# Attention: the second head group's normalisation placed behind instead of in front of the biased add of step 4 of the next unit

## What was changed

`late` keeps the summing up of a head group, in front of the add. The normalisation gets a helper of its own, which for the preceding unit is called behind the add of the same step, still in front of the copy of the bias table. For the unit's own first head group (step 32) it stays in front of the add. Nothing is added or removed.

```diff
         def late(u, k):
             if k in SUM_AT:
                 sum_up(u, SUM_AT[k])
+
+        def norms(u, k):
             if k in NORM_AT:
                 normalise(u, NORM_AT[k])
...
                 if u > 0:
                     late(u - 1, k + STEPS)
                 late(u, k)
+                norms(u, k)
                 add(u, k)
+                if u > 0:
+                    norms(u - 1, k + STEPS)
                 if k in DVE_ODD:
                     copy_fill("odd", u * FILL + DVE_ODD[k])
...
         for k in range(STEPS, LATEST + 1):
             late(NU - 1, k)
+            norms(NU - 1, k)
             first(k)
```

## The program it belongs to

```python
scores = jnp.einsum('bhid,bhjd->bhij', q, k)
rel = jnp.einsum('bhid,pd->bhip', q, rel_key)
bias = jnp.take_along_axis(rel, rel_idx, axis=3)     # rel_idx = clip(j - i + p - 1, 0, p - 1)
logits = jnp.where(causal, (scores + bias) * scale, -jnp.inf)
attn = jax.nn.softmax(logits, axis=-1)
out = jnp.einsum('bhij,bhjd->bhid', attn, v)
```

## Baseline

| what | value |
|---|---|
| time, median of 3 runs | 731.61 us (730.8 to 731.87) |
| time of the profiled execution | 730.84 us |
| its span | 729.1 us |
| PE busy | 639.7 us, 88% |
| ACT busy | 572.0 us, 78% |
| DVE busy | 538.7 us, 74% |
| stretch of one unit, 305.1 to 354.4 us | 49.30 us, granted PE clock 1.00 |
| stretch of one unit, 354.4 to 405.2 us | 50.80 us, granted PE clock 0.97 |

### Its profile

How to read it: one execution, slowest core, us unless ns; L and a number is a source line. 1 busy time by engine, 2 the same in 40 slices (tenths; PEclk the granted TensorE clock), 3 DMA queues, 4 the chain that set the end, 5 groups by cost and what they waited for, 6 DMA issues and landing times.

```text
span 729.1 us, 18945 instructions
## 1 busy us (share of the span) xinstructions
PE 639.7 (88%) x8066; PEld 464.1 (64%) x8066; DVE 538.7 (74%) x923; ACT 572.0 (78%) x660; POOL 244.3 (34%) x175
## 2 busy tenths in 40 slices
PE   4877859999999999999999999877899898998993
PEld 2333446766766766767667667655687687786682
DVE  5898687687877786887767777866677568588546
ACT  1788788989889889898798798886577868677673
POOL 2100430640912805508209027010361531831801
PEclk9989859999999999999999999988999999999998
DMA  7478433141231521422413315140300000000001
GB/s 231 103 225 246 156 106 74 47 119 39 68 100 35 123 70 40 107 63 68 101 35 88 80 35 125 40 146 1 102 2 1 0 1 1 1 30 0 11 19 61
DMA packets 39176, 52.84 MB, mean 72 GB/s; under 512 B 5656, under 2 KB 29640, under 8 KB 36680
## 3 DMA queue, kind: packets, MB, share of 16 engines
q1 hardware_dynamic: 39088, 51.58, 26.0%
HBM read 39.00 MB, written 11.81 MB: 70 GB/s over the span
## 4 chain that ended last, share of the span: by engine, by line
PE 53%; DVE 13%; ACT 13%; issue 5%; POOL 2%; DVEq 0%; ACTq 0%; POOLq 0%
PE p_o L1138 16%; PE p_s L1113 13%; PE p_z L1812 8%; PE p_z L1815 8%; DVE probs L1239 6%; ACT probs L1356 6%; PE p_s L1047 5%; POOL hid_lo L1733 1%; DVE res L1993 1%; ACT hid_hi L1916 1%; ACT o_acc L1365 1%; ACT even_b L1060 1%; ACT odd_b L1060 1%; PE p_o L1150 1%; DVE hid_lo L2017 1%
## 5 line engine op out<-in xcount | busy, mean ns | idle before, releaser
L1113 PE MATMUL p_s<-q_sb,k_sb 96*128 96x128 bf16 (+1 forms) x1600 | 170.6, 249 | 12.3 <-ACT probs L1356 6.4
L1356 ACT ACTIVATE probs<-p_s 128x1024 f32<-128x1024 f32 x160 | 156.7, 1018 | 17.7 <-DVE p_s L1248 10.8
L1138 PE MATMUL p_o<-probs,v_sb 128*32 128x128 f32 (+1 forms) x3200 | 159.2, 330 | 7.5 <-ACT o_acc L1365 4.5
L1356 ACT ACTIVATE probs<-probs 128x1024 f32<-128x1024 f32 x128 | 133.5, 1055 | 34.9 <-DVE probs L1239 34.7
L1016 POOL TENSOR_SCALAR_AFFINE_SELECT even_b<-even_b 128x2048 f32<-128x2048 f32 x31 | 74.1, 2391 | 257.9 <-ACT even_b L1060 257.9
L1113 PEld LDWEIGHTS p_s<-q_sb,k_sb 96*128 96x128 bf16 x1600 | 112.8, 100 | 71.2 <-issue 30.4
L1239 DVE TENSOR_TENSOR probs<-p_s,even_b 128x1024 f32<-128x1024 f32 x96 | 114.9, 1218 | 17.0 <-PE p_s L1113 16.9
L1138 PEld LDWEIGHTS p_o<-probs,v_sb 128*32 128x32 f32 x3200 | 84.4, 111 | 40.7 <-issue 13.6
L1812 PE MATMUL p_z<-hid_hi,h_hi 128*128 128x512 f32 x256 | 101.9, 398 | 1.7 <-POOL hid_lo L1733 1.7
L1815 PE MATMUL p_z<-hid_lo,h_hi 128*128 128x512 f32 x256 | 101.0, 395 | 0.0
L1047 PE MATMUL p_s<-q_rows,rel_w 72*128 72x64 bf16 x2048 | 82.9, 195 | 17.2 <-DVE probs L1239 8.7
(11 more groups left out here) (184 smaller groups left out, 841.2 us busy)
## 6 DMA issues: line engine op xcount, KB each, us to landing
k_sb<-k_dram SPq DMA_DIRECT2D x48, 192.0 KB
q_sb<-q_dram SPq DMA_DIRECT2D x16, 576.0 KB
q_rows<-qr_dram SPq DMA_DIRECT2D x42, 192.0 KB
q_dram<-q_parts SPq DMA_DIRECT2D x12, 256.0 KB, 5.5
k_dram<-k_parts SPq DMA_DIRECT2D x12, 256.0 KB, 5.4
qr_dram<-q_turned SPq DMA_DIRECT2D x12, 256.0 KB, 3.9
x_all<-in_L_attn_x_dram SPq DMA_DIRECT2D x4, 512.0 KB, 4.6
every<-in_L_ffn_h_w_dram SPq DMA_DIRECT2D x2, 1024.0 KB, 8.7
```

Of the source, the lines that this page charges most:

```text
L1113: last = nc.tensor.matmul(slot[:, c:c + n * BLK], k_sb[hg][:, h * S + j * BLK:h * S + (j + 1) * BLK], ap(q_sb[hg], at, [[HG * S, KROWS], [ ...
L1138: last = nc.tensor.matmul(p_o[32 * h:32 * h + 32, at:at + blocks * BLK], v_sb[hg][:, j, h * 32:(h + 1) * 32], probs[n % PBUFS][:, h, col * ...
L1356: nc.scalar.activation(to, got, ACT.Exp, scale=SCALE).then_inc(t_exp, 1)
```

## A guess before measuring

The prediction took VectorE as the bound at a unit boundary, its total work up to the add of step 5 unchanged. A gain of 0.03 us per boundary, 0.2 us for seven, gave 731.4 us, range 729.7 to 732.9.

## Measured

New time over old: 0.9978, so close to no change.

| | before | after |
|---|---|---|
| median of 22 runs each | 731.47 us (728.48 to 732.67) | 729.65 us (728.18 to 730.62) |
| ratio after to before | | 0.9978, 95% interval 0.9969 to 0.9986 |
| profiled execution | 730.84 us | 728.18 us |
| its span | 729.1 us | 726.5 us |
| PE / ACT / DVE busy | 639.7 / 572.0 / 538.7 us | 638.6 / 571.7 / 538.7 us |

A forecast was written before the change was run, and what follows sets the result against it.

The forecast's parts named there:

- VectorE bounds the boundary between two units: At a unit boundary VectorE works without a gap up to the add of step 5, while TensorE idles 1.25 us.
- TensorE's next bias table starts near 207.75 instead of 208.45: At the boundary, taking the normalisation's 0.72 us from in front of step 4's add lets TensorE's table fill start earlier.
- the value matmuls behind it near 208.45 instead of 209.02: Behind the table fill, the value matmuls wait for the normalisation, ending near 208.4, and start 0.57 us earlier.
- That gain is lost two matmul groups later: Step 7's scores wait for VectorE's unchanged add of step 5, starting at 210.57 instead of 210.60; 0.03 us per boundary remains.
- ScalarE's exponential of step 5, which was to stay where it was: ScalarE gets step 4's exponential earlier, but step 5's still waits for the unchanged add of step 5.
- The full 0.57 us a boundary: If step 7's buffer did not gate, all seven boundaries would keep 0.57 us: 727.6 us; faster by over 0.2%: chance 0.11.
- The sum: Over seven boundaries, 0.03 us each gives 0.2 us, so 731.4 us; within 0.2% had chance 0.80.
- danger: One more TensorE unit at reduced clock, 50.8 instead of 49.3 us, gives 733.1 us; slower by over 0.2%: chance 0.09.

## Looking back

### Why the prediction was right about the boundary and missed the clock

**VectorE bounds the boundary between two units: right.** VectorE works without a gap up to the add of step 5. With 31 of 32 pieces of the normalisation left out, a unit fell from 49.3 to 48.9 us, and the scores of step 7 still waited for that add.

**TensorE's next bias table starts near 207.75 instead of 208.45, the value matmuls behind it near 208.45 instead of 209.02: right, the second by 0.1 us too early.** They started at 207.75 and 208.56, which is a gain of 0.46 us for the value matmuls and not of 0.57.

**That gain is lost two matmul groups later, at the scores of step 7, which wait for VectorE's add of step 5: right.** The prediction put their start at 210.60 before and 210.57 after; it was 210.60 after, with 0.41 us of waiting for that add in front. ScalarE's exponential of step 5, which was to stay where it was, started at 210.57 against 210.55 us. A unit at full clock takes 49.30 us in both kernels. The full 0.57 us a boundary, which would have given 727.6 us, did not come.

**The sum, a gain of 0.2 us and 731.4 us in all: this is the step that failed.** The change measured 1.8 us (729.65 us against 731.47 us), and hardly any of it comes from start times at the boundary. That the time came out near the lower end of the range is therefore no success of the sum. The range of 729.7 to 732.9 us missed the median by 0.05 us at its lower end, when the time is taken as it is; against the 731.61 us that the prediction started from, the ratio of 0.9978 gives 730.0 us, inside it. "Within 0.2%" had a chance of 0.80 and "faster by over 0.2%" one of 0.11; the measured 0.22% is on the side of the latter, with an interval (0.14 to 0.31%) that spans the bound. The sum held only start times at full clock and put the clock at nothing, although the profile before had a unit of 50.80 us at a mean clock of 0.97 beside one of 49.30 us at 1.00. The clock was in the prediction only as a danger: a shifted pattern might cost one more unit at 50.8 instead of 49.3 us. Its price was right and its sign wrong. What had to be asked was what TensorE did ahead of the falls of the clock that were already there.

**The main cause of the measured outcome is the granted clock.** Before the change, TensorE stood idle at each boundary for 1.25 us in one piece. Behind two of the seven boundaries the granted clock then was 0.50, 1.2 instead of 2.4 GHz, for at least 3.2 us, and each such unit took 50.8 instead of 49.3 us. The change splits the idle time into pieces of 0.52, 0.17 and 0.41 us, and no boundary had a fall.

The Trainium skill, page "TensorE: Matmul & The Clock Gate", section "Part 1: The HAM clock gate", says that a monitor sets the engine's clock, 1.2 or 2.4 GHz, by how busy the engine has been of late; the trace agrees in both levels, 0.50 and 1.00. The same page of the Trainium skill, section "A second HAM failure mode: psum-queue depth-cycling", tells of a kernel whose short and frequent idle times between groups of matmuls make the clock swing between the two; the trace agrees in so far as 1.25 us of idle time, once a unit, stood ahead of a clock of 0.50.

Four kernels show that the idle pattern is what counts, and not VectorE's order. A fall is a stretch of granted clock 0.50 right behind a boundary:

| VectorE's order | TensorE's idle time at a boundary | falls behind the 7 boundaries, by profile | median us | ratio to before |
|---|---|---|---|---|
| old | 1.25 us in one piece | 2 and 2 | 731.47, 731.71 | 1, 1.0005 |
| new | 1.24 us in one piece, by an added wait | 2 and 2 | 731.09, 731.49 | 0.9989, 1.0004 |
| new (the change) | 0.52, 0.17 and 0.41 us | 0 and 0 | 729.65, 729.66 | 0.9978, 0.9980 |
| old, gap filled with repeated score matmuls | 0.37 us | 0 | 729.17 | 0.9969 |

Eight falls in 28 boundaries with the one long piece stand against none in 21 without it. The two falls of a profile always came behind neighbouring boundaries, so they are not eight independent cases. With VectorE's order kept new, putting the long piece back took the median from 729.66 to 731.49 us on one chip, and units at full clock stayed at 49.30 us, so the added wait itself costs nothing that shows.

In the two first profiles the account closes to 0.3 us: by the starts of successive normalisations, the units with falls cost 1.5 and 1.4 us more than the same ones of after, 2.9 us in all, against a difference of spans of 2.6 us. The medians differ by less, 1.8 us. So do the mean spans of the profiled executions, 729.7 us for the four with the long piece (729.1, 730.2, 730.7 and 728.8) and 727.9 us for the three without it (726.5, 728.2 and 728.9). In the three, a part of the 2.9 us was given back behind the attention: from VectorE's last summing up ahead of the seventh boundary to the end of the span it took 276.7, 278.2 and 278.4 us, against 276.4, 276.6 and 276.5 us in those of the four whose falls came earlier. In the two slow ones, the second profile of the changed kernel and that of the filled gap, the granted clock was 0.50 from 617.5 to 623.0 us; in the other five profiles it was 1.00 there. No run shows whether the new timing brings this later fall about or whether it came by chance.

Left open, too: why the clock falls behind some boundaries and not behind others, which vary from one execution to the next, and whether the longest single piece or the idle time within a stretch is what counts, since the change lowers both. No run separates these.

### What to carry to other kernels

When work is moved from in front of a wait to behind it, follow the gain to the next place where the same engine's total work is waited for; here it was used up within 3 us. Then look at the granted clock by stretch, and ahead of each fall look for an idle piece of TensorE: if a fall has a price (here 1.5 us), splitting or filling that piece is worth up to that price times the falls, even if no start time at full clock moves. Here two falls at 1.45 us were 2.9 us by profile, and 1.8 us were left by median, so count the falls in the whole execution and not only those in the stretch that was changed. If units of the same work have two lengths in one profile, the rows of the slow one say what to remove, and a few executions have to be looked at, since the falls move.

### What the runs showed of the hardware that was not expected

- An idle piece of TensorE as short as 1.25 us was followed by a granted clock of 0.50 behind 8 of 28 boundaries; at one of them TensorE had been busy 1.36 of the 2.60 us in front. Pieces of 0.52, 0.17 and 0.41 us, at one boundary between 207.2 and 210.6 us, were followed by none in 14.
- An idle piece does not settle it alone. Behind the attention TensorE stood idle for 2.0 us up to its matmuls at 615 to 620 us in each of the seven profiles of the table, and the clock was 0.50 a few us later in two of them.
- Useless matmuls made the kernel faster: eight more score matmuls in the gap, at each of the seven boundaries, brought 0.31% (0.18 to 0.43%) in the old order.
